# DLRM tower on one core: pair products loaded into the first layer's operand by bands of four neighbouring diagonals

### What is the reference?

```python
e = jnp.stack([tbl_0[ids[:, 0]], ..., tbl_31[ids[:, 31]]], axis=1)      # (2048, 32, 128)
dot = jnp.einsum('bnd,bmd->bnm', e, e)
z = dot[:, iu, ju]                                                      # upper triangle, 496 values
h = jnp.concatenate([z, dense_ctx], axis=1)                             # (2048, 512)
h = jnp.maximum(h @ W_top1 + b_top1, 0.0)                               # 512 -> 512
h = jnp.maximum(h @ W_top2 + b_top2, 0.0)                               # 512 -> 256
y = h @ W_top3                                                          # 256 -> 1
```

### Which lines change?

In `pairs`, one load now brings a band of four neighbouring diagonals into 32 partitions: band b holds diagonals 4b to 4b+3, which stand behind each other in DRAM, so that a piece of four times 32 samples, 512 bytes, is copied where it was 128 bytes. Four loads of 32 partitions replace sixteen. A plane r is then the r-th diagonal of every band; its samples stand in runs of 32, 512 bytes apart, and the first layer reads them in that form. The rows of the first weight matrix are put in the same order. In the last block the third layer of the block before is moved ahead of a turn, the first of four column blocks of the front half's first layer runs between the second and the third quarter of the last dots, and the back half's first layer goes by column blocks, all planes of one after another, behind one wait for all loads.

```diff
--- before.py
+++ after.py
@@ -65,13 +65,15 @@
 
 
 
+
 QUADS = 4
 QT = P // QUADS
 ROW = FEATS * QT
 DOTS = FEATS * ROW
 QUAD = DOTS + DENSE * QT
-SLABS = DENSE
-PLANES = SLABS * FEATS // P
+DIAGONALS = DENSE
+BANDS = 4
+PLANES = DIAGONALS // BANDS
 PARTS = 4
 PT = QT // PARTS
 
@@ -130,12 +132,13 @@
         low = sb("low", [P, CHUNK_AT[NL] * P], F32R)
         embT = sb("embT", [P, BS, FEATS])
         dots_sb = sb("dots_sb", [P, FEATS, QT])
-        pairs = sb("pairs", [P, PLANES, BS])
+        pairs = sb("pairs", [P, BLOCK_TILES * QUADS, PLANES, QT])
         eye_sb = sb("eye_sb", [P, P])
 
         place = sb("place", [P, PLANES * H1 + C1 * H2 + C1 * BS])
+        pairs_flat = pairs[:].rearrange("p q r t -> p (q r t)")
         raw_dots = dots_sb[0:RP, :, :].rearrange("p m t -> p (m t)")
-        raw_pairs = pairs[0:RP, :, :].rearrange("p r b -> p (r b)")
+        raw_pairs = pairs_flat[0:RP, :]
         raw = [raw_dots if RAW_AT[j] == "dots" else raw_pairs if RAW_AT[j] == "pairs" else
                place[0:RP, RAW_AT[j]:RAW_AT[j] + CHUNKS[j] * P] for j in range(NL)]
         w1_sb = place[:, 0:PLANES * H1].rearrange("p (r n) -> p r n", r=PLANES)
@@ -152,9 +155,9 @@
         ids_sb = embT[:, 0:TILES, :].bitcast(I32)
         select_in = dots_sb[0:NL, :, :].rearrange("p m t -> p (m t)")[:, 0:NL * P // 2]
         select_sb = select_in.bitcast(F16).rearrange("p (j q) -> p j q", j=NL)
-        lookup_sb = pairs[0:BLOCKS * NL, 0, :].bitcast(I32)
-        lookup_wrapped = pairs[0:BLOCKS * NL, 1, :]
-        wrapped = pairs[:, 2:4, :].rearrange("p r b -> p (r b)").rearrange("p (t f) -> p t f", f=FEATS)
+        lookup_sb = pairs_flat[0:BLOCKS * NL, 0:BS].bitcast(I32)
+        lookup_wrapped = pairs_flat[0:BLOCKS * NL, BS:2 * BS]
+        wrapped = pairs_flat[:, 2 * BS:2 * BS + TILES * FEATS].rearrange("p (t f) -> p t f", f=FEATS)
 
         lookup_rows = nc.dram_tensor("lookup_rows", (BLOCKS, NL * BS), F16).ap()
         spread = nc.dram_tensor("spread", (BLOCKS * BLOCK_TILES * QUADS, QUAD), F32).ap()
@@ -206,7 +209,7 @@
         moved_dve = sem("moved_dve")
         dots_stored = sem("dots_stored")
         pairs_loaded = sem("pairs_loaded")
-        last_loaded = [sem(f"last_loaded{r}") for r in range(PLANES)]
+        last_loaded = sem("last_loaded")
         last1_out = sem("last1_out")
         last2_out = sem("last2_out")
         relu_dve = sem("relu_dve")
@@ -228,14 +231,13 @@
                                 dots_sb[32 * s:32 * s + 32, :, :].rearrange("p m t -> p (m t)")
                                 ).then_inc(dots_stored, DMA)
 
-        def load_slabs(queue, k, h0, halves, slabs, loaded):
-
-            for d in slabs:
-                rows = 32 * (d % 4)
-                src = bass.AP(tensor=spread.tensor, offset=half_no(k, h0) * QUADS * QUAD + (d + 1) * QT,
-                              ap=[[ROW + QT, FEATS], [QUAD, halves * QUADS], [1, QT]])
-                queue.dma_start(pairs[rows:rows + 32, d // 4, h0 * P:(h0 + halves) * P].rearrange(
-                    "p (q t) -> p q t", t=QT), src).then_inc(loaded[d // 4], DMA)
+        def load_pairs(queue, k, h0, halves, bands, loaded):
+
+            for d in bands:
+                src = bass.AP(tensor=spread.tensor, offset=half_no(k, h0) * QUADS * QUAD + (PLANES * d + 1) * QT,
+                              ap=[[ROW + QT, FEATS], [QUAD, halves * QUADS], [1, PLANES * QT]])
+                queue.dma_start(pairs[FEATS * d:FEATS * (d + 1), h0 * QUADS:(h0 + halves) * QUADS, :, :].rearrange(
+                    "p q r t -> p q (r t)"), src).then_inc(loaded, DMA)
 
         block = ctx.enter_context(nc.Block())
 
@@ -279,7 +281,7 @@
                     if k > 1:
 
                         sp.wait_ge(layer_out, (C1 + C2) * (k - 2) + C1)
-                    load_slabs(sp, k - 1, 0, 2, range(0, SLABS, 2), PLANES * [pairs_loaded])
+                    load_pairs(sp, k - 1, 0, 2, (0, 1), pairs_loaded)
                 if k < LAST:
                     if k > 0:
                         load_rows(k + 1, 0)
@@ -287,10 +289,10 @@
                 store_dots(sp, k, 0, range(QUADS))
             sp.wait_ge(dots_stored, (half_no(LAST, 0) + 1) * QUADS * DMA)
             sp.wait_ge(layer_out, (C1 + C2) * (LAST - 1) + C1)
-            load_slabs(sp, LAST, 0, 1, range(SLABS), PLANES * [pairs_loaded])
+            load_pairs(sp, LAST, 0, 1, range(BANDS), pairs_loaded)
             store_dots(sp, LAST, 1, (0, 1))
             sp.wait_ge(dots_stored, BLOCKS * BLOCK_TILES * QUADS * DMA)
-            load_slabs(sp, LAST, 1, 1, range(0, SLABS, 2), last_loaded)
+            load_pairs(sp, LAST, 1, 1, (0, 1), last_loaded)
 
             sp.wait_ge(y_moved, BLOCKS + 2)
             sp.dma_start(out.rearrange("(p t) o -> p (t o)", t=TILES), y_sb[:]).then_inc(stored, DMA)
@@ -391,6 +393,11 @@
 
             def relu(ps, dst, bias, done=relu_dve):
                 nc.vector.tensor_scalar(dst, ps, bias, 0.0, ALU.add, ALU.max).then_inc(done, 1)
+
+            def relu_first(c):
+
+                dve.wait_ge(layer_out, (C1 + C2) * LAST + (c + 1))
+                relu(hidden[c % 2][:, HALVES[0]], h1T[:, c, HALVES[0]], b1_sb[:, c:c + 1], relu_done)
 
             dve.sem_inc(y_moved)
             dve.wait_ge(first_rows_loaded, DMA)
@@ -434,10 +441,11 @@
                     make_onehots(k + 1, 2, slice(1, None))
                     shift_rows(k + 1, 1)
                     make_onehots(k + 1, EARLY, slice(0, 1))
+                else:
+                    relu_first(0)
                 move_dots(k, 1)
-            for c in range(C1):
-                dve.wait_ge(layer_out, (C1 + C2) * LAST + (c + 1))
-                relu(hidden[c % 2][:, HALVES[0]], h1T[:, c, HALVES[0]], b1_sb[:, c:c + 1], relu_done)
+            for c in range(1, C1):
+                relu_first(c)
             for c in range(C2):
                 dve.wait_ge(layer_out, (C1 + C2) * LAST + (C1 + c + 1))
                 relu(hidden[c][:, HALVES[0]], h2T[:, c, HALVES[0]], b2_sb[:, c:c + 1])
@@ -550,7 +558,7 @@
                         if k > 1:
 
                             act.wait_ge(layer_out, (C1 + C2) * (k - 2) + C1)
-                        load_slabs(act, k - 1, 0, 2, range(1, SLABS, 2), PLANES * [pairs_loaded])
+                        load_pairs(act, k - 1, 0, 2, (2, 3), pairs_loaded)
                 relu(k - 1, 0)
                 move_turned(k, 0, GROUPS - 1)
                 relu(k - 1, 1)
@@ -578,7 +586,7 @@
             move_dots(LAST, 1)
             store_dots(act, LAST, 1, (2, 3))
             act.wait_ge(dots_stored, BLOCKS * BLOCK_TILES * QUADS * DMA)
-            load_slabs(act, LAST, 1, 1, range(1, SLABS, 2), last_loaded)
+            load_pairs(act, LAST, 1, 1, (2, 3), last_loaded)
             for c in range(0, C1, 2):
                 act.wait_ge(last1_out, c + 1)
                 nc.scalar.activation(h1T[:, c, HALVES[1]], last1[c], ACT.Relu, bias=b1_sb[:, c:c + 1]
@@ -635,12 +643,15 @@
                 if part == PARTS - 1:
                     inst.then_inc(dotted, 1)
 
-            def layer1(rnd, c, cols=slice(0, BS)):
+            def operand(r, quads):
+                return pairs[:, quads, r, :]
+
+            def layer1(rnd, c, cols=slice(0, BS), quads=slice(0, BLOCK_TILES * QUADS)):
 
                 pe.wait_ge(relu_done, (C1 + C2) * rnd + (c + 1))
                 for r in range(PLANES):
                     inst = nc.tensor.matmul(hidden[c % 2][:, cols], w1_sb[:, r, c * P:(c + 1) * P],
-                                            pairs[:, r, cols], start=(r == 0), stop=(r == PLANES - 1))
+                                            operand(r, quads), start=(r == 0), stop=(r == PLANES - 1))
                 inst.then_inc(layer_out, 1)
 
             def layer2(rnd, c, cols=slice(0, BS)):
@@ -700,7 +711,7 @@
                 for i in range(EARLY, LOOKUPS):
                     turn(k, 0, i - EARLY + 1)
                     look_up(k, i)
-                pe.wait_ge(pairs_loaded, SLABS * DMA * k)
+                pe.wait_ge(pairs_loaded, BANDS * DMA * k)
 
                 pe.wait_ge(y_moved, k)
                 layer1(k - 1, 0)
@@ -741,31 +752,31 @@
             turn(LAST, 1, 2)
             turn(LAST, 1, 3)
             layer2(LAST - 1, 1)
+            layer3(LAST - 1, range(2))
             turn(LAST, 1, 4)
             dot(LAST, 1, 0)
             dot(LAST, 1, 1)
-            layer3(LAST - 1, range(2))
+            pe.wait_ge(pairs_loaded, BANDS * DMA * BLOCKS)
+            pe.wait_ge(y_moved, BLOCKS)
+            layer1(LAST, 0, HALVES[0], slice(0, QUADS))
             dot(LAST, 1, 2)
             dot(LAST, 1, 3)
-            pe.wait_ge(pairs_loaded, SLABS * DMA * BLOCKS)
-            pe.wait_ge(y_moved, BLOCKS)
-            for c in range(C1):
-                layer1(LAST, c, HALVES[0])
+            for c in range(1, C1):
+                layer1(LAST, c, HALVES[0], slice(0, QUADS))
             for c in range(C2):
                 layer2(LAST, c, HALVES[0])
 
```

(25 more changed lines are left out.)

### What did one profiled run look like?

The page is one execution under the profiler, slowest core; times in us unless marked ns, Lnnn a source line. Parts: engine busy times, 40 slices in busy tenths (PEclk is TensorE's granted clock), DMA queues, the critical chain, the costliest instruction groups (busy, mean ns, idle before and its releaser), DMA issues.

```text
span 437.8 us, 15341 instructions
## 1 busy us (share of the span) xinstructions
PE 398.7 (91%) x6556; PEld 363.4 (83%) x6556; DVE 282.1 (64%) x896; ACT 124.2 (28%) x256; POOL 305.8 (70%) x324
## 2 busy tenths in 40 slices
PE   2588889999999999999999999999999999999667
PEld 1577789889988899888988899888988899888557
DVE  3999588993299555993299654993389752960011
ACT  2745223223321331222322331232232332223201
POOL 4777777777777777777777777777777777777100
PEclk9999999999999999999999999999999999999969
DMA  7996632833236232642236331542336331442330
GB/s 212 239 235 178 237 99 60 183 95 99 57 106 154 66 102 54 152 119 79 78 101 134 90 102 53 133 138 54 102 79 155 91 101 51 117 87 57 84 83 2
DMA packets 54163, 48.34 MB, mean 110 GB/s; under 512 B 42888, under 2 KB 43208, under 8 KB 54000
## 3 DMA queue, kind: packets, MB, share of 16 engines
q1 hardware_dynamic: 26728, 24.48, 20.5%
q0 software_dynamic: 10240, 20.99, 18.8%
q10 hardware_dynamic: 17160, 2.42, 3.5%
HBM read 39.40 MB, written 8.58 MB: 110 GB/s over the span
## 4 chain that ended last, share of the span: by engine, by line
PE 63%; DVE 28%; DMA 3%; SPq 2%; ACTq 1%; issue 1%; ACT 0%
PE looked L603 26%; DVE onehot L377 19%; PE hidden L642 13%; PE dots L632 11%; PE trans L616 6%; PE hidden L649 5%; DVE low L349 4%; DVE onehot L374 4%; SPq L237 2%; DMA first_rows_sb<-first_rows 2%; DVE dots_sb L385 1%; PE hidden L657 1%; ACTq L237 1%; DMA pairs<-spread 1%; DMA spread<-dots_sb 1%
## 5 line engine op out<-in xcount | busy, mean ns | idle before, releaser
L312 POOL DMA_INDIRECT gathered<-tbl,rows_all x320 | 305.6, 955 | 101.6 <-issue 96.3
L603 PE MATMUL looked<-onehot,high 125*128 125x256 f32 x816 | 209.3, 295 | 18.6 <-DVE onehot L377 6.7
L377 DVE TENSOR_SCALAR_CACHE_REDUCE onehot<-row_sb 125x512 fp32r<-125x512 f16 (+1 forms) x364 | 219.5, 670 | 0.5
L603 PE MATMUL looked<-onehot,low 125*128 125x256 f32 x816 | 200.5, 284 | 0.0
L603 PEld LDWEIGHTS looked<-onehot,high 125*128 125x128 f32 x816 | 156.9, 192 | 27.3 <-issue 13.4
L603 PEld LDWEIGHTS looked<-onehot,low 125*128 125x128 f32 x816 | 157.3, 193 | 0.0
L487 ACT COPY embT<-looked 128x256 f32<-128x256 f32 x96 | 33.1, 395 | 143.0 <-PE looked L603 139.3
L479 ACT COPY embT<-trans 128x512 f32<-128x512 f32 x80 | 47.2, 590 | 64.8 <-PE trans L616 40.2
L642 PE MATMUL hidden<-pairs,place 128*128 128x256 f32 (+1 forms) x256 | 59.7, 381 | 3.5 <-DMA pairs<-spread 3.5
L632 PEld LDWEIGHTS dots<-embT 128*32 128x32 f32 x4096 | 45.6, 110 | 17.5 <-issue 11.8
L385 DVE COPY dots_sb<-dots 128x512 f32<-128x512 f32 x16 | 11.1, 692 | 71.8 <-PE dots L632 71.8
(11 more groups left out here) (51 smaller groups left out, 91.6 us busy)
## 6 DMA issues: line engine op xcount, KB each, us to landing
spread<-dots_sb SPq DMA_DIRECT2D x62, 128.0 KB
row_sb<-lookup_rows SPq DMA_DIRECT2D x14, 384.0 KB, 4.0
gathered<-tbl,rows_all POOLq DMA_INDIRECT x320
place<-tbl SPq DMA_DIRECT2D x6, 448.0 KB
pairs<-spread SPq DMA_DIRECT2D x56, 32.0 KB
pairs<-spread ACTq DMA_DIRECT2D x56, 32.0 KB
place<-tbl SPq DMA_DIRECT2D x3, 560.0 KB
place<-w SPq DMA_DIRECT2D x1, 1024.0 KB
```

Source lines behind the costliest of these rows:

```text
L312: nc.gpsimd.indirect_dma_start(out=gathered[:, n % SLOTS, j, :], out_offset=None, in_=tables[f], in_offset=bass.IndirectOffsetOnAxis(ap=ro ...
L377: inst = nc.vector.tensor_scalar(ones, rows, float(c), None, ALU.is_equal, ALU.add, accum_out=marks[0:RP, mark:mark + 1])
L603: inst = nc.tensor.matmul(looked[i % BANKS][:, j - 2 * i, :], part[0:RP, cols], onehot[0:RP, place, j - 2 * i, :], start=(c == 0 and j == ...
```

### How long did it take before?

| | |
|---|---|
| Median of 3 executions | 439.37 us (438.82 to 442.49) |
| Profiled execution | 439.58 us, span 437.8 us |
| TensorE matmuls busy | 398.7 us (91%) |
| GpSimd busy | 305.8 us (70%), last gather ends at 407.6 us |
| VectorE / ScalarE busy | 282.1 us (64%) / 124.2 us (28%) |
| Loads of `pairs`, blocks 0 to 6 | 8 on each of two queues, 32 KB each |
| Loads of `pairs`, last block | 16 for the front half on one queue, 8 on each of two queues for the back half, 16 KB each, 1.7 to 1.9 us from issue to landing |
| Layer 3 of block 6, between the dots parts of the last half | 1.05 us from 413.09 us |
| Last half: dots moved, stores landed | copy by VectorE at 416.72 us, landed at 421.5 us |

### What did the forecast say?

Gathers on GpSimd bound the kernel up to 407 us, then the last block's tail counts. Starting the last first layer 4.1 us earlier, less 2.3 us if the clock falls, gave a likeliest saving of 3.8: 435.6 us, range 433.6 to 438.2.

### What happened to the run time?

Faster: a run takes 0.7% less time than it did.

| | before | after |
|---|---|---|
| Median | 438.92 us (17 executions) | 437.18 us (17 executions, 434.65 to 440.58) |
| Ratio | | 0.993, 95% interval 0.9906 to 0.9954 |
| Profiled execution | 439.58 us, span 437.8 us | 440.58 us, span 438.8 us |

What follows compares the result with a forecast made beforehand.

Steps and rivals of the forecast that it cites:

- this cause and this place: Last block's tail: four loads at 0.45 to 0.5 us replace 16 issued over 8.71 us; back half's queues 0.9 for 3.74 us.
- the likeliest case of the forecast: Last block's tail: the likeliest saving was put at 3.8 us, giving 435.6 us.
- the one with the clock's fall: TensorE idles 2.5 us before last first layer; 4.7 us at half clock give back 2.3 us; somewhat less likely than not.
- two chains: Before the last first layer: front half's layers 1 and 2 end near 422 us; back half's loads land near 424.5.
- The start of the last stage: Last block, back half: its first layer, which began at 428.60 us, begins near 424.5, 4.1 us earlier.
- what follows it is as long as before: From the last first layer on: the work keeps its length, so the 4.1 us earlier start is kept.
- The dots did not end where they did: Last block's dots were to end near 416.7 us as before, layer 3 making room for early first-layer instructions.
- the eight early instructions: Between parts of the last dots: eight first-layer instructions of about 0.11 us at full clock replace layer 3's 1.05 us.
- the 3.55 us wait: Before the front half's first layer in the last block: this TensorE wait goes, and with it the clock's fall.
- The gathers do not set the pace alone: Up to 407 us gathers set the pace, 305.6 us on GpSimd plus 96.3 us issuing; wider loads save nothing in blocks 0 to 6.
- What had been feared: First layer's reads: runs 512 bytes apart slow its stages 20%, some 10 us, giving about 445 us; slower by over 1%, 0.05.

### Why was the prediction right, and which of its steps missed?

**The main cause.** The change saved 3.1 us (ratio 0.993, 0.9906 to 0.9954) because the operand of the last block comes by fewer loads, and a load costs its queue a median of 0.43 us whether it carries 16 or 64 KB. Sixteen loads took 8.71 us to issue (the longest alone 1.69 us), four take 1.74 us; eight on each of two queues took up to 3.74 us, two take up to 0.84 us. With the wide loads and the work up to the front half's layers in its old order, the kernel had the same ratio, 0.9929 (0.9895 to 0.9963). The forecast, 435.6 us with a saving of 3.8 us, named this cause and this place. The median came out at 437.18 us, inside the range, against 438.92 us before. By these medians the saving is 1.7 us and by the ratio 3.1 us; so the times do not settle whether the likeliest case of the forecast or the one with the clock's fall (4.1 less 2.3, or 1.8 us) came nearer.

**Wide loads for one half alone gained nothing.** The forecast took the start of the last first layer as the later of two chains: TensorE getting through the front half, and the last half's stores and loads. With wide loads for only the front half the kernel took 1.0009 times the time before (0.9974 to 1.0044), with wide loads for only the last half 1.0015 times (0.998 to 1.005). With the last half's loads narrow the trace shows why: TensorE waited 3.06 us for them, and behind the wait the clock fell to half and the stage took 5.75 us for 4.02. With the front half's loads narrow it does not: TensorE waited only 0.38 us for them, since its dots had stopped for 2.49 us and ended late. That each chain by itself holds the gain back is so far shown for the last half's loads, and for the front half's only by the times.

**The start of the last stage was right.** It, the first layer of the last half, was to begin 4.1 us earlier; counted from the copy of the front half's dots it began 3.97 us earlier, 20.82 us for 24.79. With the wide loads and the old order of work, where the last stage took 4.02 us as before, it began 4.15 us earlier, counted from TensorE's last turn of gathered rows (13.95 us for 18.10).

**The step that missed: "what follows it is as long as before".** The stage took 5.74 us for 4.02, at a granted clock of 0.50 behind a wait of 1.88 us. The forecast had named this fall, as "somewhat less likely than not", with 2.3 us; in the traced execution it cost 1.7 us. With that wait filled by products that nobody reads, the same instructions ran at a clock of 1.00 and took 4.0 us. It does not strike every execution: of the 17 after the change 5 had a mean granted clock of 1.000 over the whole span (median 435.7 us), 4 had 0.996 (436.1 us), 6 had 0.992 (437.7 us), and the two below 0.99 took 439.65 and 440.58 us. Where in the span the clock fell in the executions without a trace is not on record. In 46 executions of the kernel before, none was above 0.996. The Trainium skill ("TensorE: Matmul & The Clock Gate", "What's actually happening") says that an idle array falls to 1.2 GHz and a busy one gets 2.4 GHz; the trace agrees, with 0.50 and 1.00 of 2.4 GHz.

**The dots did not end where they did.** The forecast had the eight early instructions at full clock, 0.9 us in all, in the place of 1.05 us of layer 3. They took 1.83 us, most of it at half clock, the clock having fallen at 415 us after a stretch of one-column products, copies and waits; the first two quarters of the dots took 1.94 us for 1.29. A shorter stop in the dots, 0.42 us for 1.09, gave some of this back, and the copy of the last dots came 0.70 us later, counted from that of the front half's. The forecast also had the clock's fall in the front half go with the 3.55 us wait. The wait went, and the clock fell all the same: at 415 us here, and with the old order of work behind a stop of 1.27 us in the dots, so that the front half's 32 instructions took 5.20 us there, for 6.05 before. The early column block gave nothing that the times show: without it, and without the rest of the new order, the ratio was the same. The traces show a price: it takes work out of the stretch in which the last half's loads are awaited. In the three traces without it in which those loads were wide, TensorE had no wait ahead of the last first layer, and the stage took 4.02, 4.02 and 4.12 us at a clock of 1.00; with it there was the wait of 1.88 us and the clock's fall. With narrow loads the whole new order is harmful, at 1.0178 times the time before (four executions), since TensorE stands 4.63 us in front of the early block with the last dots behind.

**The gathers do not set the pace alone.** The forecast said that they did up to 407 us. In the trace before, one turn near the end waited 1.5 us for them (its last gather ended on GpSimd at 407.6 us). In the trace after, none did towards the end: TensorE had lost 3.3 us in the first 50 us, where it was busy for less and then ran at half clock, and never made it up. Other executions, with and without the change, show this start anywhere in between: the copy of the front half's dots began between 403.75 and 407.13 us in eight traces. It moves single executions by as much as the change does, and it is not the change's: a kernel with the wide loads in blocks 0 to 6 and for the front half had 403.75 us.

**What had been feared did not come.** The first layer reads runs of 32 samples, 512 bytes apart, at the speed of before: 0.379 us is the median matmul record in both traces, and the line's matmuls were busy for 59.7 us before and 58.5 us after. That rules out the case by which the forecast would have ended slower, near 445 us.

**What stays open.** What stops the dots, for 0.4 to 2.8 us, was not tested; it is seen only beside a transfer on the instruction queue. Whether the kernel with narrow loads for the front half lost its gain to these loads or to that stop is open too. What the early column block costs or gives by itself in the kernel's time is smaller than these runs resolve.

### What carries over to other kernels?

Where a chain ends in many small loads of one queue, count its length as loads times the issue time of one (0.43 us here as the median; sixteen in a row took 8.4 to 9.1 us, the longest of each sixteen being 1.25 to 1.69 us) plus one landing, and make each load wider by laying its rows out as they stand in DRAM. Shorten both chains that meet at a stage: here the times showed no gain from either alone. Then look at what TensorE does in the wait that is left: in the traced execution 1.9 us of it cost 1.7 us more, at half clock, in the stage behind it. And before work is moved forward out of such a stretch, ask what will fill the stretch.

### What did the runs show of the hardware that was not expected?

A run of small matmuls (128 by 32, 128 of them in about 1.3 us) stopped in its middle with no semaphore to wait for, after 84 to 101 of them: 0.42 us after the change, 1.09 us before it, 1.27 us with the wide loads alone, 2.29 and once more 1.53 us, 2.55 us, 2.81 us and 2.49 us in others. In each of these traces a transfer of 0.02 MB on the instruction queue fell in the gap or within about 3 us ahead of it; such transfers also came without a stop, as at 413.5 us after the change. In the gaps of 1.27 us and more the granted clock fell to 0.50 and made the work behind slower as well; in those of 0.42 and 1.09 us it stayed at 1.00.

A load from DRAM with 512-byte pieces and 64 KB cost its queue as little as one with 128-byte pieces and 16 KB (0.43 us), and landed 0.3 us later (2.0 to 2.2 us for 1.7 to 1.9). The Trainium skill ("DMA: Bandwidth & Descriptors", "Anatomy of one DMA — SWDGE (gpsimd) path") gives a DMA issued by GpSimd a fixed time of about 2.0 us that does not grow with its size, most of it spent in its completion. The landing times of these two queues, which are not GpSimd's, are of that size and hardly grow with the bytes; how they divide no run here shows.
